# First pass: where SyncE issues the middle and cross-attention weight loads

## What was changed

Nine loads that SyncE issued before the first round, behind the small vectors, are issued in the round f = 1: after the load of x(1), before the fetch of the state tile (0, 3). By then SyncE has issued the store of v(0) and the fetches of the state tiles (0, 0) to (0, 2). No load is added or dropped.

```diff
+            def load_weights():
+                for tile, name in loads:
+                    sp.dma_start(tile[:], w[name].rearrange("(c p) n -> p c n", p=P)).then_inc(loaded, 16)
+                for tile, name in ((gnw, "L0_attn_gn_w"), (gnb, "L0_attn_gn_b")):
+                    sp.dma_start(tile[:], w[name].rearrange("h i -> (h i)").partition_broadcast(P)).then_inc(loaded, 16)
+                sp.dma_start(bout[:], w["L0_xattn_b_out"].partition_broadcast(P)).then_inc(loaded, 16)
+
             def body(f, s, a, b, e):
                 if f is not None and not (isinstance(f, int) and f == 0):
                     load_x(f)
+                if isinstance(f, int) and f == 1:
+                    load_weights()
                 if a is not None:
                     load_mid(a)
                     load_ctx(a)
@@ -436,11 +445,6 @@
             sp.dma_start(gate[:], w["L0_xattn_gate"].partition_broadcast(P)).then_inc(vectors_in, 16)
-            for tile, name in loads:
-                sp.dma_start(tile[:], w[name].rearrange("(c p) n -> p c n", p=P)).then_inc(loaded, 16)
-            for tile, name in ((gnw, "L0_attn_gn_w"), (gnb, "L0_attn_gn_b")):
-                sp.dma_start(tile[:], w[name].rearrange("h i -> (h i)").partition_broadcast(P)).then_inc(loaded, 16)
-            sp.dma_start(bout[:], w["L0_xattn_b_out"].partition_broadcast(P)).then_inc(loaded, 16)
             rounds(sp, body)
```

## The computation

```python
def _L0_attn_ref(x, ln1_w, mu_r, ..., Wr, Wk, Wv, Wg, Wo, w0, wA, wB, u, gn_w, gn_b, ln2_w, ffn_w1, ffn_w2):
    h = rms_norm(x, ln1_w)
    xx = jnp.pad(h[:, :-1], ((0, 0), (1, 0), (0, 0))) - h
    ...
    r = (xr @ Wr).reshape(B, T, H, dk)
    k = (xk @ Wk).reshape(B, T, H, dk)
    v = (xv @ Wv).reshape(B, T, H, dk)
    ...
    def step(S, inps):
        rt, kt, vt, dt = inps
        kv = kt[..., :, None] * vt[..., None, :]
        o = jnp.einsum('bhk,bhkv->bhv', rt, S + u[None, :, :, None] * kv)
        S = dt[..., None] * S + kv
        return (S, o)
    ...
    x = x + o @ Wo
    h2 = rms_norm(x, ln2_w)
    return x + jax.nn.gelu(h2 @ ffn_w1, approximate=False) @ ffn_w2

def _L0_xattn_ref(x, context, ln_gamma, ln_beta, w_q, w_kv, w_out, b_out, gate):
    ...
    attn = jax.nn.softmax(scores, axis=-1)
    out = jnp.einsum('bhqk,bkhd->bqhd', attn, v).reshape(B, SQ, INNER)
    return (out @ w_out + b_out) * jnp.tanh(gate[0])
```

## Where the time went without the edit

| what | value |
|---|---|
| median of 3 runs | 2114.94 us (2108.43 to 2125.67) |
| the profiled execution | 2103.74 us, span 2101.9 us |
| mean granted TensorE clock | 0.939 of full speed |
| TensorE matmul busy | 1837.7 us (87%) |
| VectorE busy | 1542.8 us (73%) |
| ScalarE busy | 1183.4 us (56%) |
| `v_scratch` store, state load | 128 KB, 512 KB each |

### Its profile

The page is one execution under the profiler, slowest core; times in us unless marked ns, Lnnn a source line. Parts: engine busy times, 40 slices in busy tenths (PEclk is TensorE's granted clock), DMA queues, the critical chain, the costliest instruction groups (busy, mean ns, idle before and its releaser), DMA issues. The chain is left out here.

```text
span 2101.9 us, 33023 instructions
## 1 busy us (share of the span) xinstructions
PE 1837.7 (87%) x10292; PEld 1309.8 (62%) x10300; DVE 1542.8 (73%) x3078; ACT 1183.4 (56%) x2873; POOL 388.6 (18%) x276
## 2 busy tenths in 40 slices
PE   3478999999999999999999999999964759888885
PEld 2256777767777777777767777767742235555563
DVE  4989787887877878787887877863227956776674
ACT  1125666666666666666666666666653435555542
POOL 1122122121221213122121221211000001222122
PEclk7679999999999999999999999999986869999988
DMA  7422213222132221213222132210002111212211
GB/s 224 99 68 69 68 54 88 61 70 67 48 85 62 68 80 50 75 50 84 65 70 65 50 85 56 70 30 16 11 16 88 50 35 61 75 60 73 72 60 46
DMA packets 80707, 137.78 MB, mean 66 GB/s; under 512 B 6044, under 2 KB 57096, under 8 KB 80392
## 3 DMA queue, kind: packets, MB, share of 16 engines
q1 hardware_dynamic: 79208, 135.86, 22.5%
q10 hardware_dynamic: 1440, 1.18, 0.2%
HBM read 107.66 MB, written 16.78 MB: 59 GB/s over the span
## 5 line engine op out<-in xcount | busy, mean ns | idle before, releaser
L866 DVE TENSOR_TENSOR_SCAN a_state<-a_dT,a_state 128x256 f32<-128x256 f32 x512 | 352.2, 750 | 7.3 <-ACT a_dT L584 0.3
L466 POOL TENSOR_TENSOR a_rstd<-a_var,a_mhalf 128x2 f32<-128x2 f32 x80 | 111.1, 1388 | 852.1 <-DVE a_var L931 423.2
L628 ACT ACTIVATE a_ex<-a_S,a_nmax 128x256 f32<-128x256 f32 x512 | 238.2, 476 | 50.4 <-DVE a_nmax L942 48.8
L647 ACT ACTIVATE a_exT<-a_X 128x512 f32<-128x512 f32 x256 | 153.1, 598 | 185.6 <-PE a_X L1300 184.0
L942 DVE TENSOR_REDUCE a_nmax<-a_S 128x2 f32<-128x512 f32 x256 | 162.5, 676 | 118.0 <-PE a_S L1286 118.0
L637 ACT ACTIVATE a_ex<-a_ex,a_erec 128x256 f32<-128x256 f32 x512 | 217.1, 499 | 7.6 <-DVE a_erec L947 7.6
L858 DVE TENSOR_TENSOR a_state<-a_state,a_kT 128x1024 f32<-128x1024 f32 x128 | 162.9, 1273 | 13.1 <-DMA a_state<-v_scratch 13.1
L1315 PE MATMUL a_V<-a_exT,a_xv 128*64 128x256 f32 x1024 | 141.6, 398 | 34.1 <-ACT a_exT L647 34.1
L1300 PE MATMUL a_X<-a_ident,a_ex 128*128 128x128 f32 x1024 | 157.4, 276 | 11.8 <-ACT a_exT L647 8.9
L877 DVE TENSOR_TENSOR a_rS<-a_state,a_rT 128x1020 f32<-128x1020 f32 x128 | 155.7, 1216 | 8.1 <-PE a_O L1214 3.3
L1300 PEld LDWEIGHTS a_X<-a_ident,a_ex 128*128 128x128 f32 x1024 | 123.7, 141 | 50.4 <-issue 19.9
(11 more groups left out here) (292 smaller groups left out, 3536.2 us busy)
## 6 DMA issues: line engine op xcount, KB each, us to landing
a_state<-v_scratch SPq DMA_DIRECT2D x128, 512.0 KB
a_x<-in_x SPq DMA_DIRECT2D x16, 256.0 KB, 11.7
v_scratch<-a_vT SPq DMA_DIRECT2D x32, 128.0 KB
a_xm<-in_x SPq DMA_DIRECT2D x16, 256.0 KB, 2.8
a_cx<-in_ctx SPq DMA_DIRECT2D x16, 256.0 KB, 3.0
a_xr<-a_xw SPq DMA_DIRECT2D x16, 256.0 KB, 2.4
x_scratch<-a_x SPq DMA_DIRECT2D x16, 256.0 KB, 6.1
y_scratch<-a_y SPq DMA_DIRECT2D x16, 256.0 KB, 2.2
```

What stands on the lines that cost most here:

```text
L628: ins = act.activation(ex[n % 4][:, t, :], s_bank[i][:, t * T:(t + 1) * T], ACT.Exp, bias=nmax[:, n, t:t + 1], accum_out=esum[:, n, t:t + 1])
L647: act.activation(exT[i][:], x_bank[:], ACT.Copy).then_inc(x_free.sem, 1)
L866: ins = dve.tensor_tensor_scan(state[u % 4][:, k, :], dT[:, u // NJ, :], state[u % 4][:, k, :], 0.0, ALU.mult, ALU.add)
```

## On the chip

About level: a run takes 0.43% more time than it did.

| | before | with the change |
|---|---|---|
| median of 22 runs each | 2116.41 us (2104.69 to 2125.67) | 2127.17 us (2114.14 to 2135.97) |
| ratio | | 1.0043, 95% interval 1.0024 to 1.0062 |
| the profiled execution's span | 2101.9 us | 2134.0 us |
| mean granted TensorE clock in it | 0.939 | 0.926 |

The account below looks back on a forecast made before the run. The first two rounds were taken as bound by a chain (v(0) stored, read back as tile (0, 0)), then by VectorE. A loss of about 4 us less 1.7 us gained, on 2114.94 us, gave 2117 us, range 2104 to 2129 us.

Parts of the forecast that it names:

- the likeliest case: Whole kernel: 2117 us, no change; chance 0.91 for a time within 1% of the kernel before.
- The loss of 2 us: Whole kernel: a loss of about 4 us less the 1.7 us gained, some 2 us more on 2114.94 us.
- The store of v(0) lands about 1.7 us earlier: First rounds: weights no longer ahead of this store, so VectorE's keys on tile (0, 0) begin near 33.4 us, not 35.06.
- Nothing ahead of that store was held by the weights: Before the store of v(0): no work waited for the weights, whose own user starts only in the third round.
- Tile (0, 3) lands between 54 and 64 us: Second round: 6.9 MB ahead of tile (0, 3) take 17.4 us; it lands by about 54 us or near 64 us.
- The slow end: Second round: weights start only when x(1) is in, end at 59.3 us; VectorE waits 9 to 10 us, net 8 us.
- A loss of about 4 us between these ends: Tile (0, 3): a loss taken between no loss and net 8 us, before subtracting the 1.7 us gained.
- The hope: Second round: weights fill gaps the state fetches leave, are through near 49 us, and tile (0, 3) costs no loss.
- A shift of VectorE's start is handed on to the end about one for one: From tile (0, 0) on, VectorE has little idle time until TensorE takes over, so the end shifts about equally.
- About 2125 us for a strict queue: Strongest way to a slower end: VectorE waits 9 to 10 us, with TensorE at a lower clock behind it.

## Afterwards

### Why the prediction was right on the verdict, and which term it mis-sized

The prediction was 2117 us with a range of 2104 to 2129 us and no change over 1%. Measured were 2127.17 us against 2116.41 us. The verdict and the range held; the likeliest case was too good, by 10 us, of which 1.5 us are the time before (2114.94 us from 3 runs then). The loss of 2 us, put below what can be resolved, was 9 us and was resolved. That the range held is due to its width on the slow side and not to the sum.

**The main cause.** VectorE works through batch 0 in eight state tiles, each fetched by SyncE. The 6784 KB of weights now stand between the fetches of the tiles (0, 2) and (0, 3), the third and the fourth, in SyncE's order. SyncE got through issuing them only at 59.28 us, and VectorE, which had done the tile before, stood idle for 10.6 us until tile (0, 3) landed. It began on it at 70.6 us, and at 68.9 us in a second profiled execution, against 56.2 us before. With the weights issued one step later the wait left this tile and stood at the next one, 10.2 us; with half of the weights moved VectorE's wait at the tile fell to 1.3 us and the first pass ended 3.6 us late instead of 10 to 14 us (most of that was there already at x(1), the input of batch 1, 1.9 us late). So the late tile is due to the order and the bytes, and it is the late tile that the time at the end shows: with no load moved, but VectorE kept busy with fills so that it began on the tile 18.7 us late, the kernel became 15.9 us slower (interval 11.9 to 19.9 us).

**The store of v(0) lands about 1.7 us earlier: right.** This is the store from which the tiles of batch 0 are read back. SyncE's wait for it fell from 5.3 to 3.6 us, and VectorE's start on tile (0, 0) moved from 35.06 to 34.06 us. With the weights issued behind all eight tiles the second round ran 1.9 us ahead. How much the old place cost varies: in another execution with the weights there, the one with the fills, the wait was 4.4 us.

**Nothing ahead of that store was held by the weights: right.** The store of v(0) was issued at 21.72 us before and at 22.17 us after. From 10 to 20 us the DMA engines moved 399 GB/s before and nothing after: the old place shows no cost but that 1 to 2 us, because the transfer ran under the front stage's work.

**Tile (0, 3) lands between 54 and 64 us: the term that was mis-sized.** It was there at 70.6 us. The slow end had x(1) in at 41.9 us, then the weights at 399 GB/s until 59.3 us, then 5 us for the tile. The weights did not wait for x(1): they moved beside it and beside the state fetches, at 164 GB/s for all together with the DMA engines 94% busy, where state fetches and x(1) without weights had moved 142 GB/s with the engines 56% busy. So the weights made x(1) late (47.3 us instead of 43.6 us) and won no time by starting early: held back until x(1) had landed, SyncE was through with them 1.8 us sooner. And the tile took 11.3 us from its issue to VectorE's start, not 5 us. The last weights were still moving when it was issued (`bout`, issued at 58.85 us, landed 7.5 us later), and 5 us was short without them too: tile (0, 0) had taken 6.7 us before, from 28.32 to 35.06 us. That the 59.3 us of the sum and the end of SyncE's issuing (59.28 us) agree is chance; the sum had all weights landed by then, and the last was in at about 66.4 us.

The Trainium skill, DMA: Bandwidth & Descriptors, section Queues, rings and completion order, says that each DMA engine consumes descriptors in ring order, but that a data descriptor carries no barrier, so a later one may finish its write before an earlier one. The trace agrees on the order: x(1) was in at 47.3 us, `wo`, the first load behind it, at 47.5 us (17.8 us after its issue at 29.74 us), and tile (0, 3) after all the weights. It shows no transfer that overtook another, and that weights issued behind x(1) delay it is not what that sentence says.

**A loss of about 4 us between these ends: the wrong choice.** The prediction took half-way between no wait and the slow end. The slow end was the truth, and more. The hope was that the weights would fill gaps which the state fetches leave in the DMA engines (a busy share of 0.56). That share was no room for weights here: with them in it, the engines became busy, and the bytes hardly more. The sum is loose besides: half of a wait of 9.5 us less the 1.7 us gained is 3 us and not 2 us, and 17.4 us from the end of x(1)'s issue (30.94 less 1.7 us) lead to 46.6 us and not to 49 us.

**A shift of VectorE's start is handed on to the end about one for one: right to within a few us.** In one profiled execution 14.4 us stood at tile (0, 3) and 14.4 us at the last tile of the first pass. In another 2.85 us of 12.7 us were given back where TensorE's granted clock was full in a stretch in which it had been half before. With the fills, 18.7 us grew to 20.4 us. The measured 0.43% is 9 us, with an interval of 5 to 13 us; a second batch of runs had 0.66%, or 14 us, with an interval of 11 to 17 us. What stays open is how much of the shift an average execution keeps.

**About 2125 us for a strict queue**, the slower case that the prediction gave beside its forecast, named the wait (9 to 10 us; it was 10.6 us) and nearly the time. The queue was not strict, as the late x(1) shows, and TensorE at a lower clock behind the wait is not shown as a cost: the mean granted clock was 0.926 in one profiled execution with the change and 0.935 in another with the same waits, against 0.939 before.

### What to carry to other kernels

The bulk load cost 1 to 2 us at its old place, where the DMA engines were otherwise idle. Before such a load is moved out of the way of an urgent small transfer, look for the urgent transfers behind its new place: here the next fetch in the issue order waited for the issue of the load, until 59 us instead of 31 us, and then for its last bytes. The new place has to be one with no urgent fetch for as long as the load takes; in this kernel none of the three places tried in the second round was one, and with one step's delay the same wait of 10 us only changed its tile. The Trainium skill, DMA: Bandwidth & Descriptors, section Issuing engines are not separate DMA queues, says that transfers issued by different engines still run on the same 16 DMA engines; no run here issued the weights from another engine, so whether that would have freed SyncE for tile (0, 3), and what it would have gained, is open.

### What the runs showed of the hardware

- State fetches and weights mix badly in this kernel. The state fetch, in which each row of 4 KB is read for many partitions, moved 142 GB/s with x(1) beside it at a DMA busy share of 0.56, the weights alone moved 399 GB/s, and both together 164 GB/s at 0.94. Single packets got longer: in the packet records a packet of 8 KB, which only the weights have, took 0.31 us (median) with the weights alone and 0.80 us beside the state fetches. Why is not shown.
- SyncE is held at the issue of a large load when much is queued already. The first load, `wo`, took it 0.43 to 0.46 us in both kernels. The load of `wq`, four loads later, took it 5.62 us before, 13.53 us with the change and 18.56 us behind one more state tile; with the weights held until x(1) had landed it took 5.56 us.
